# Small column copies moved to ScalarE, with a new order around the turned maxima and the first value copy

## The diff under test

The three kinds of column copies leave VectorE for ScalarE, where they come at steps of their own. ScalarE casts the turned maxima before the third exponential of a unit instead of after it, and VectorE takes their low half after the third reduction instead of the fourth. The casts of w1 and w2 stand inside the first batch, behind the first value copy, instead of ahead of the batches. (`one(b)` is the column of batch `b`.)

```diff
 # ScalarE
+            def columns(b):
+                if isinstance(b, int) and b == 0:
+                    act.wait_ge(mod_step, 4)
+                wait(act, xm_lo_ok, 2 * b)
+                wait(act, xm_hi_ok, 2 * b)
+                act.copy(gain_now[:, 0, :, None], gain[:, 0, :, one(b)]).then_inc(gain_ok, 1)
+            def bias_columns(b):
+                if isinstance(b, int) and b == 0:
+                    act.wait_ge(bias_ok, 1)
+                wait(act, qk_ok, 4 * b)
+                act.copy(qk_bias_now[:, :, None], qk_bias[:, :, one(b)]).then_inc(qk_bias_ok, 1)
+            def value_bias_columns(b):
+                wait(act, at_lo_ok, 2 * b)
+                wait(act, at_hi_ok, 2 * b)
+                if isinstance(b, int) and b == 0:
+                    act.wait_ge(bias_ok, 2)
+                act.copy(v_bias_now[:, :, None], v_bias[:, :, one(b)]).then_inc(v_bias_ok, 1)
+            def split_mlp_weights():
+                act.wait_ge(mlp_in, 32)
+                act.copy(w1_hi[:, :, :], w1_raw).then_inc(mlp_hi_ok, 1)
+                act.copy(w2_hi[:, :, :], w2_raw).then_inc(mlp_hi_ok, 1)
...
                     for t in range(TILES):
+                        if t == 2 and live(s - 1, UNITS):
+                            wait(act, max_turned, s)
...
+                            act.copy(m_hi[:, :], max_bank(g)).then_inc(m_hi_ok, 1)
                         if live(s - LAG, UNITS):
...
                             act.activation(probs[:, kt % 2, h, :], bank[:, :], ACT.Exp,
                                            scale=float(HD) ** -0.5).then_inc(exp_ok, 1)
-                        if t == 2 and live(s - 1, UNITS):
-                            wait(act, max_turned, s)
...
-                            act.copy(m_hi[:, :], max_bank(g)).then_inc(m_hi_ok, 1)
                         if t == 2 and live(s - 3, UNITS):
                             take_pv(s - 3)
+                        if live(i + 1, B) and not (isinstance(i, int) and i == 0):
+                            if (g, t) == (0, 5):
+                                columns(i + 1)
+                            if (g, t) == (1, 1):
+                                bias_columns(i + 1)
+                        if live(i, B) and live(i - 1, B) and (g, t) == (2, 1):
+                            value_bias_columns(i - 1)
                         if live(i, B):
...
+                            if isinstance(i, int) and i == 0 and (g, t) == (0, 4):
+                                split_mlp_weights()
                             if (g, t) in values_at(i):
                                 take_v(i, values_at(i).index((g, t)))
...
             weight_hi(1)
+            columns(0)
             take_x(0, 0)
...
+            bias_columns(0)
             take_first_qk(0, work)
...
             take_qk(0, 3, shifted[1])
-            act.wait_ge(mlp_in, 32)
-            act.copy(w1_hi[:, :, :], w1_raw).then_inc(mlp_hi_ok, 1)
-            act.copy(w2_hi[:, :, :], w2_raw).then_inc(mlp_hi_ok, 1)
+            columns(1)
+            bias_columns(1)
...
                         if isinstance(j, int) and j == 0 and f in (0, 3):
+                            if f == 0:
+                                value_bias_columns(B - 1)
                             take_attn(B - 1, f // 3)
 # VectorE: columns, bias_columns, value_bias_columns and their calls are gone
                         if live(s, UNITS):
+                            if (g, t) == (0, 7) and live(i + 1, B) and not (isinstance(i, int) and i == 0):
+                                wait(dve, bn_ok, i + 2)
                             wait(dve, scores_ok, TILES * s + t + 1)
...
-                        if t == 3 and live(s - 1, UNITS):
+                        if t == 2 and live(s - 1, UNITS):
                             take_max(s - 1, g)
...
                             if (g, t) == (0, 7):
-                                wait(dve, bn_ok, i + 2)
-                                columns(i + 1)
                                 mean_variance(i + 1, stats_ok)
-                            if (g, t) == (1, 0):
-                                bias_columns(i + 1)
...
-                        if live(i - 1, B) and (g, t) == (2, TILES - 1):
-                            value_bias_columns(i - 1)
```

More of the change, by code:

```diff
@@ L567, in batch @@
                         kt, _, _, h = prob_tile(t)
+                        if t == 2 and live(s - 1, UNITS):
+                            wait(act, max_turned, s)
+                            if live(s - 2, UNITS):
+                                wait(act, max_in[g % 2], (16 * (s - 2 + 2 - g % 2)) if isinstance(s, int)
+                                     else 64 * i + 16 * (g - g % 2))
+                            act.copy(m_hi[:, :], max_bank(g)).then_inc(m_hi_ok, 1)
                         if live(s - LAG, UNITS):
@@ L577, in batch @@
                                            scale=float(HD) ** -0.5).then_inc(exp_ok, 1)
-                        if t == 2 and live(s - 1, UNITS):
-                            wait(act, max_turned, s)
-                            if live(s - 2, UNITS):
-                                wait(act, max_in[g % 2], (16 * (s - 2 + 2 - g % 2)) if isinstance(s, int)
-                                     else 64 * i + 16 * (g - g % 2))
-                            act.copy(m_hi[:, :], max_bank(g)).then_inc(m_hi_ok, 1)
                         if t == 2 and live(s - 3, UNITS):
                             take_pv(s - 3)
+                        if live(i + 1, B) and not (isinstance(i, int) and i == 0):
[5 more added lines that the diff above has]
+                            value_bias_columns(i - 1)
                         if live(i, B):
@@ L704, in normalise @@
                     last.then_inc(done, 1)
[L706 to L714, removed]
             def take_x(b, c, bank=work):
@@ L719, in take_x @@
                                          xm_hi[:, c, :].bitcast(F32), ALU.mult, ALU.subtract).then_inc(xm_lo_ok, 1)
-            def value_bias_columns(b):
-                dve.tensor_copy(v_bias_now[:, :, None], v_bias[:, :, one(b)]).then_inc(v_bias_ok, 1)
             def take_attn(b, half):
@@ L776, in modulation @@
                 dve.wait_ge(mod_step, 4)
-                columns(0)
                 dve.tensor_tensor(offs[:, 0, :, :], offs[:, 0, :, :], mod[:, 0, 0:C, :], ALU.add).then_inc(mod_step, 1)
@@ L824, in _ @@
                               ALU.add).then_inc(bias_ok, 1)
-            dve.wait_ge(bias_ok, 1)
-            bias_columns(0)
             take_first_qk(0, work)
@@ L831, in _ @@
             dve.wait_ge(bn_ok, 2)
-            columns(1)
             mean_variance(1, stats_ok)
@@ L839, in _ @@
             add_modulation_bias(1, pv, MOD)
-            bias_columns(1)
             def batch(i):
```

## The program it belongs to

```python
xn = layernorm(x) * ln1_w + ln1_b
shift_a, scale_a = split(t_emb @ wt_attn + bt_attn)
xn = xn * (1 + scale_a) + shift_a
q, k, v = xn @ wq + bq, xn @ wk + bk, xn @ wv + bv      # 16 heads of 16
attn = softmax(q @ k.T / sqrt(16)) @ v
x = x + attn @ wo + bo
xn = modulate(layernorm(x) * ln2_w + ln2_b, split(t_emb @ wt_ffn + bt_ffn))
x = x + gelu(xn @ w1 + b1) @ w2 + b2
```

## Baseline

| what | value |
|---|---|
| time, median of 3 runs | 723.66 us (723.34 to 724.4) |
| the profiled execution's own time | 725.8 us |
| its span in the trace | 724.0 us |
| TensorE (PE) busy | 692.4 us, 96% |
| VectorE (DVE) busy | 493.3 us, 68% |
| ScalarE (ACT) busy | 447.5 us, 62% |
| GpSimd (POOL) busy | 276.7 us, 38% |
| chain that ended last | PE 73%, DVE 16%, issue 5%, ACT 2% |
| TensorE's granted clock, first five of 40 slices | 0.9, 0.7, 0.5, 0.5, 0.9 |

### One profiled run, no edit

The page is one execution under the profiler, slowest core; times in us unless marked ns, Lnnn a source line. Parts: engine busy times, 40 slices in busy tenths (PEclk is TensorE's granted clock), DMA queues, the critical chain, the costliest instruction groups (busy, mean ns, idle before and its releaser), DMA issues.

```text
span 724.0 us, 13938 instructions
## 1 busy us (share of the span) xinstructions
PE 692.4 (96%) x4269; PEld 417.4 (58%) x4269; DVE 493.3 (68%) x926; ACT 447.5 (62%) x833; POOL 276.7 (38%) x247
## 2 busy tenths in 40 slices
PE   8879999999999999999999999999999999999997
PEld 8534344444444445444444444434388999999996
DVE  4466888788798888988879888798233555445410
ACT  3124777767767776776876776777854554455442
POOL 6670243225207306213421620400054566646653
PEclk9755999999999999999999999999999999999999
DMA  5724322212221122212221122210000000000001
GB/s 191 192 59 156 106 60 64 57 44 52 66 59 45 44 63 60 55 44 50 64 63 45 44 63 63 53 45 3 1 1 1 30 30 21 7 29 29 29 0 59
DMA packets 25144, 38.94 MB, mean 54 GB/s; under 512 B 6646, under 2 KB 10012, under 8 KB 25116
## 3 DMA queue, kind: packets, MB, share of 16 engines
q1 hardware_dynamic: 22812, 32.55, 17.6%
q10 hardware_dynamic: 2304, 6.03, 2.2%
HBM read 8.67 MB, written 4.19 MB: 18 GB/s over the span
## 4 chain that ended last, share of the span: by engine, by line
PE 73%; DVE 16%; issue 5%; ACT 2%; DMA 1%; POOL 1%; SPq 1%; DVEq 1%; POOLq 0%; ACTq 0%
PE scores L953 12%; PE work L953 12%; PE pv L1021 11%; PE shifted L1057 11%; DVE neg_max L851 10%; PE scores L1039 7%; PE shifted L1257 6%; PE pv L1257 3%; PE scores L1257 3%; PE work L1010 1%; DMA probs<-in_L_cond_w_dram 1%; PE scores L966 1%; PE work L971 1%; DVE qk_bias_now L714 1%; DVE stats L686 1%
## 5 line engine op out<-in xcount | busy, mean ns | idle before, releaser
L851 DVE TENSOR_REDUCE neg_max<-scores 128x1 f32<-128x512 f32 x512 | 329.9, 683 | 80.7 <-PE scores L1039 79.9
L576 ACT ACTIVATE probs<-shifted 128x512 f32<-128x512 f32 x504 | 277.3, 600 | 79.5 <-PE shifted L1057 77.0
L1039 PE MATMUL scores<-k_stack,q_stack 48*128 48x512 f32 x512 | 203.6, 479 | 14.5 <-DVE neg_max L851 10.9
L1057 PE MATMUL shifted<-q_stack,k_stack 50*128 50x512 f32 x504 | 197.2, 461 | 0.1
L1057 PEld LDWEIGHTS shifted<-q_stack,k_stack 50*128 50x128 f32 x504 | 81.4, 187 | 126.7 <-ACT probs L576 106.1
L1021 PE MATMUL pv<-probs,v_ones 128*32 128x512 f32 x1024 | 137.3, 608 | 0.3 <-ACT probs L576 0.2
L506 POOL TENSOR_TENSOR q_stack<-probs,q_stack 128x512 fp32r<-128x512 f32 x64 | 82.9, 1300 | 102.9 <-ACT probs L665 97.8
L1039 PEld LDWEIGHTS scores<-k_stack,q_stack 48*128 48x128 f32 x512 | 82.7, 193 | 39.8 <-DVE neg_max L851 31.5
L662 ACT ACTIVATE q_stack<-scores,b_now 128x512 fp32r<-128x512 f32 x64 | 44.2, 690 | 87.0 <-PE scores L953 87.0
L371 POOL TENSOR_TENSOR rstd<-mean_var,eps 128x4 f32<-128x4 f32 x16 | 3.2, 202 | 169.7 <-DVE mean_var L692 169.7
L701 DVE TENSOR_SCALAR xhat<-resid,mean_var,rstd 128x256 f32 (+1 forms) x36 | 36.6, 1078 | 25.0 <-POOL rstd L373 25.0
(11 more groups left out here) (195 smaller groups left out, 1150.1 us busy)
## 6 DMA issues: line engine op xcount, KB each, us to landing
q_stack<-q_hi SPq DMA_DIRECT2D x128, 64.0 KB, 2.2
k_stack<-k_hi SPq DMA_DIRECT2D x124, 64.0 KB, 2.2
q_stack<-q_lo SPq DMA_DIRECT2D x64, 64.0 KB, 2.2
k_stack<-k_lo SPq DMA_DIRECT2D x64, 64.0 KB, 2.2
out_dram<-resid ACTq DMA_DIRECT2D x8, 512.0 KB, 2.6
resid<-in_x_dram SPq DMA_DIRECT2D x1, 3072.0 KB, 10.3
probs<-in_L_cond_w_dram SPq DMA_DIRECT2D x2, 1024.0 KB, 7.6
resid<-in_x_dram ACTq DMA_DIRECT2D x1, 512.0 KB, 3.5
```

Source lines behind the costliest of these rows:

```text
L576: act.activation(probs[:, kt % 2, h, :], bank[:, :], ACT.Exp, scale=float(HD) ** -0.5).then_inc(exp_ok, 1)
L851: dve.tensor_reduce(neg_max[:, g % 2, col:col + 1], score_bank(g, t)[:, :], AX.X, ALU.max, negate=True).then_inc(max_ok, 1)
L1039: pe.matmul(score_bank(g, t)[:, :], q_stack[rows, g, pair, P * qt:P * qt + P], k_stack[rows, g, pair, :], start=True, stop=True).then_inc( ...
L1057: pe.matmul(shifted_bank(i, slot, t)[:, :], k_stack[rows, slot, pair, P * kt:P * kt + P], q_stack[rows, slot, pair, :], start=True, stop=T ...
```

## A guess before measuring

It took ScalarE's casts to hold up TensorE at the start, and nearly full TensorE, with VectorE's row maxima beside it, to limit the batches. The sum: 723.66 - 3 (start) - 3 (batches) = 717.7 us, range 713.5 to 721.6 us.

## Timing with the edit

The kernel now needs 1.5% less time.

| | before | after |
|---|---|---|
| time, median | 724.03 us (4 runs) | 713.63 us (713.3 to 714.54, 4 runs) |
| ratio | | 0.9854 (95% interval 0.9842 to 0.9866) |
| the profiled execution's own time | 725.8 us | 713.45 us |
| its span | 724.0 us | 711.6 us |

What follows compares the result with a forecast made beforehand.

Steps and rivals of the forecast that it cites:

- The wait at the start: First value copy goes ahead of the w1 and w2 casts; TensorE's 3.08 us standstill goes, about 3 us off the end.
- The batches, 3 us for copies and order together: In the batches, TensorE's waits for maximum reductions, 6.2 + 1.7 = 7.9 us, bound the gain; a good third, 3 us, returns.
- All three copies, 2.3 us of VectorE per batch, mostly slack: VectorE loses copies of 1.73, 0.46 and 0.16 us per batch; most is slack, as TensorE has other work meanwhile.
- The new order shortens part of the same waits: Low half of turned maxima ahead of the fourth reduction lets the sixth score product start earlier; within the 3 us.
- The way to slower: Third exponential waits behind turned maxima; starving TensorE 0.3 us in 30 units costs 9 us, ending near 729.7 us; slower 0.06.
- ScalarE had room: ScalarE, busy for 62% of the span, gets three tiny copies per batch and has idle time for them.

## Afterwards

### Why the prediction had the direction right and the size wrong

The kernel gained 10.4 us by the medians, where 6 were forecast. The main cause of the gain is that VectorE, which feeds TensorE the row maxima, delivers them sooner without the column copies. Putting these copies back alone made the changed kernel 5.2 us slower (718.6 us). The old order around the turned maxima, put back alone, made it 3.1 us slower (716.98 us). Both are by the ratios and uncertain by 1.5 to 2 us. The rest is the casts of w1 and w2: moved alone, they took 3.1 us off the kernel before. In what follows, a unit is timed by ScalarE's cast of its turned maxima, of which there are 32.

- **The wait at the start, 3 us: right.** The first value copy went ahead of the casts, and the 3.08 us for which TensorE had waited went away. With the casts moved alone the kernel took 720.7 us, 3.1 us less. The casts took 1.90 and 1.89 us as before, and TensorE did not wait for them.

- **The batches, 3 us for copies and order together: this term was mis-sized, and it is the step that failed.** The prediction summed TensorE's recorded waits for the maxima between 130 and 480 us, called the 7.9 us a bound and took a good third. In the traces copies and order are worth up to 8.31 us: 4.58 us behind the fourth cast of the maxima, and 3.73 us in the first batch, which those rows left out and in which the clock has a part (below). In the later batches, too, the rows told only a part. Over six of them the kernel became 4.53 us shorter, of which TensorE's idle time gives 1.94 us and its busy time 2.59 us. The waits before turning the maxima went from 1.7 us to none; those before score products stayed (6.2 us before, 6.8 us after). The rest came out of matmuls that the profile counts as busy: where VectorE's copy delayed the reductions, two score products spanned 1.08 us instead of 0.73 us, with no wait recorded. Between 130 and 480 us the gain, 3.8 us, stayed below 7.9 us all the same, but by luck: the bound did not count this time.

- **All three copies, 2.3 us of VectorE per batch, mostly slack: right in kind.** About a third came back, 0.76 us per batch. The query and key bias copy alone cost 0.43 us per batch, mostly as busy time, and the value bias copy alone 0.32 us, mostly as the recorded wait before turning the maxima. They add up to the 0.75 us of all three together, so the gain copy of 0.16 us cost nothing that shows. The value bias copy, 0.46 us long, cost nearly as much as the one of 1.73 us: length did not set the price.

- **The new order shortens part of the same waits: failed.** With the copies back on VectorE and the new order kept, the later batches were as long as before the change: at the fourth cast of the maxima this kernel was 8.28 us ahead of the one before, at the last 8.34 us. The order paid in the first batch. There the low half of the maxima stood behind a reduction that itself had to wait for a score product, and TensorE waited twice for that low half, 0.9 us in all, and not at all with the new order. The order took 0.78 us off a unit at the lower of the two clock levels (granted clock 0.50) and 0.62 us off one at the higher.

- **The clock was not in the sum.** A granted clock of 0.50 lasted until 72.3 us before and until 62.8 us after, 9.4 and 5.1 us past the second cast of the maxima. From the second to the third cast, 17.00 us became 14.68 us. In the two kernels with a single copy put back, whose work up to 100 us is that of the change, the clock rose 6.5 and 6.6 us past the second cast, and they took 0.57 and 0.65 us longer to the third: some 0.4 us for each us of half clock. By this estimate the earlier rise gives about 1.8 of the 2.32 us, and so about half of the 3.73 us of the first batch. How much of that belongs to the change is not settled. With the old order of the maxima the clock rose 8.3 us past the second cast, with the casts put back 7.2 us, with the copies put back 5.0 us; but those two kernels with the same work as the change differ from it by 1.4 and 1.5 us, so part is chance.

- **The way to slower, a third exponential held up behind the cast of the maxima: did not happen.** That cast took 0.25 us, and TensorE's rows of waits in the batches show none for an exponential. ScalarE had room, as forecast: its copies took 0.18 to 0.20 us each.

In the traces the parts add up: 1.28 us of faster first matmuls (chance), 3.20 us for the casts and the start, 3.73 us for order and clock in the first batch, 4.58 us for the copies, 12.79 us in all at the last unit. The medians say 10.4 us, mainly because the profiled execution of the kernel before was 1.8 us slower than its median.

### What to carry to other kernels

A list of recorded waits does not hold all that a relieved neighbour engine can give back: here 2.59 of 4.53 us lay in time that the profile counts as busy. Compare the start-to-start time of the same pair of instructions with and without the load. Read the waits in every stretch where the change acts, above all the one at the lower clock, and take a tiny copy off an engine by what it delays, not by its own length: here 0.46 us cost almost as much as 1.73 us.

### What the runs showed of the hardware

- A copy of 128x4 floats took 0.17 us on VectorE at 19.34 us in the kernel before, while GpSimd ran no instruction, and 1.73 us in the batches, where it ended 0.03 us behind GpSimd's subtraction; the copy of 128x2 floats ended 0.03 us behind another one. In the last batch of the kernel before, with no GpSimd instruction beside it, the copy of 128x2 floats took 0.16 us instead of 0.45 us, and that batch gained only 0.05 us from the change. On ScalarE the copies took 0.18 to 0.20 us, one of them (24.04 us, after) inside the same subtraction. VectorE's reductions, which read PSUM, kept their 0.68 us. The Trainium skill, in "SBUF — State Buffer", section "Who interferes with whom", says that VectorE and GpSimd share a port pair as an exclusive lock, which a VectorE copy in a two-port mode takes and a reduction does not; the traces agree, with the two end times, though none names the mode of a copy.
- TensorE's same 36 first matmuls took between 5.74 and 7.12 us in the eight profiles. Between 2.0 and 4.0 us 11 of them show in the kernel before and 11 in the one after, between 5.5 and 7.0 us 9 and 16: one execution came to the faster pace earlier. The granted clock reads 1.00 in every us of that stretch in all eight, so it does not show a rise there. The Trainium skill, in "TensorE: Matmul & The Clock Gate", section "What's actually happening", says that the point where the clock rises varies from run to run of the same kernel. The change of pace fits this, with 1.4 us between the shortest and the longest, which is as much as the smaller effects of this study.
